# Re-timing the attention steps of a fused attention and sparse-FFN kernel, with its loads, stores and last layernorm

**Profiler page.** The page is one execution under the profiler, slowest core; times in us unless marked ns, Lnnn a source line. Parts: engine busy times, 40 slices in busy tenths (PEclk is TensorE's granted clock), DMA queues, the critical chain, the costliest instruction groups (busy, mean ns, idle before and its releaser), DMA issues.

```text
span 3048.0 us, 30735 instructions; the slowest of 8 cores (3030.1 to 3048.0 us)
## 1 busy us (share of the span) xinstructions
PE 2701.8 (89%) x12294; PEld 1234.7 (41%) x12544; DVE 1005.2 (33%) x1122; ACT 521.4 (17%) x743; POOL 120.9 (4%) x231
## 2 busy tenths in 40 slices
PE   0067869788999999999999999996999999999996
PEld 0033334333444444444444444443444444444442
DVE  5646567677233323332333233322001101002002
ACT  3344456554000000000000000000000000000000
POOL 3000000000000000000000000000000000000000
PEclk9998889889999999999999999998999999999998
DMA  9999978778688651452353233012946747757632
GB/s 177 166 169 207 198 221 204 188 207 223 178 216 185 113 104 41 84 97 54 72 104 61 57 76 76 15 48 96 318 184 226 272 176 244 259 191 246 237 138 83
DMA packets 78828, 473.39 MB, mean 155 GB/s; under 512 B 8672, under 2 KB 8672, under 8 KB 50016
## 3 DMA queue, kind: packets, MB, share of 16 engines
q1 hardware_dynamic: 41392, 302.04, 29.5%
q0 software_dynamic: 32688, 135.81, 26.7%
q10 hardware_dynamic: 4608, 33.56, 3.6%
HBM read 506.50 MB, written 125.83 MB: 207 GB/s over the span
## 4 chain that ended last, share of the span: by engine, by line
PE 78%; DMA 8%; ACT 5%; DVE 5%; issue 3%; ACTq 0%; DVEq 0%; SPq 0%; POOLq 0%
PE ps L445 29%; PE ps L419 25%; PE ps L416 24%; DMA xt<-x 7%; ACT u L611 1%; DVE yt L512 1%; ACT u L605 1%; DVE st6a L501 1%; DVE S L496 1%; ACT vst L642 1%; ACT vst L653 1%; DVE S L471 1%; DMA hsb<-hsd 0%; PE ps L390 0%; DMA eye_s<-eye 0%
## 5 line engine op out<-in xcount | busy, mean ns | idle before, releaser
L419 PE MATMUL ps<-vT,wpk 128*128 128x512 bf16 x4096 | 1571.4, 384 | 11.4 <-ACT vT L662 1.7
L416 PE MATMUL ps<-vT,wpk 128*128 128x512 bf16 x3928 | 1507.7, 384 | 1.5 <-DVE h L528 1.5
L445 PE MATMUL ps<-wdb,hsb 128*128 128x512 bf16 x4014 | 882.8, 380 | 28.5 <-DMA hsb<-hsd 24.2
L445 PEld LDWEIGHTS ps<-wdb,hsb 128*128 128x128 bf16 x4096 | 401.4, 98 | 509.9 <-issue 28.5
L416 PEld LDWEIGHTS ps<-vT,wpk 128*128 128x128 bf16 x4096 | 405.1, 99 | 498.5 <-issue 42.4
L419 PEld LDWEIGHTS ps<-vT,wpk 128*128 128x128 bf16 x4096 | 405.0, 99 | 493.3 <-issue 36.7
L528 DVE TENSOR_TENSOR h<-sg,ps 128x512 bf16<-128x512 f32 x256 | 175.3, 685 | 1099.2 <-ACT sg L674 1097.5
L674 ACT ACTIVATE sg<-ps 128x512 f32<-128x512 f32 x256 | 152.4, 597 | 1345.7 <-PE ps L419 1345.3
L714 DVE BATCH_NORM_STATS2 st6z<-zb 128x6 f32<-128x512 f32 x64 | 43.1, 689 | 755.2 <-ACT zb L700 755.2
L390 PE MATMUL ps<-eye_s,vst 128*128 128x128 bf16 x256 | 28.0, 296 | 278.0 <-ACT vst L653 278.0
L700 ACT COPY zb<-ps 128x512 f32<-128x512 f32 x64 | 37.0, 584 | 803.8 <-PE ps L445 803.8
(11 more groups left out here) (54 smaller groups left out, 747.0 us busy)
## 6 DMA issues: line engine op xcount, KB each, us to landing
wdb<-wdc SPq DMA_DIRECT2D x64, 2048.0 KB, 9.4
wpk<-guc SPq DMA_DIRECT2D x96, 1024.0 KB, 9.3
wpk<-gu POOLq DMA_DIRECT2D x80, 512.0 KB, 13.0
hsd<-h SPq DMA_DIRECT2D x64, 512.0 KB, 8.4
wdc<-wd POOLq DMA_DIRECT2D x64, 512.0 KB, 15.8
hsb<-hsd SPq DMA_DIRECT2D x32, 1024.0 KB, 12.6
guc<-gu POOLq DMA_DIRECT2D x48, 512.0 KB, 164.0
xt<-x ACTq DMA_DIRECT2D x16, 1024.0 KB, 21.1
```

The costliest lines, as they stand in the source:

```text
L416: t.matmul(gp[q % 3], wp[:, 256 * k:256 * k + 128], mv, start=(k == 0), stop=(k == KT - 1), skip_group_check=True)
L419: mm = t.matmul(pp[q % 3], wp[:, 256 * k + 128:256 * k + 256], mv, start=(k == 0), stop=(k == KT - 1), skip_group_check=True)
L445: mm = t.matmul(z, hsb[sc][:, c * G + rt * 128:c * G + rt * 128 + 128], wdb[n % NWB][:, c * HD + q * 512:c * HD + q * 512 + 512], start=(s ...
```

**Starting point.**

- time, median of 3 runs (lowest to highest): 3038.09 us (3037.33 to 3038.92)
- the profiled execution's own time: 3049.59 us
- its span on the slowest core (core 4): 3048.0 us
- spans of all 8 cores: 3030.1 to 3048.0 us
- PE busy with matmuls: 2701.8 us, 89% of the span
- DVE busy, ACT busy: 1005.2 us (33%), 521.4 us (17%)
- DMA, whole span: 473.39 MB, mean 155 GB/s

**Computes.**

```python
x = x + _layernorm(attn(_layernorm(x)))         # attn: x @ (Wr + Wc) + bias over the last axis (2048)
x = x + _layernorm(ffn(_layernorm(x)))
# Wr[i, j] = w0[i] * dv0 ** (j - i),  Wc[i, j] = w1[j] * dv1 ** (j - i)  for j >= i, else 0
# ffn: h = silu(x @ w_gate) * (x @ w_up)        w_gate, w_up: 2048 x 8192
#      keep of each 4 neighbours of h the 2 with the largest |h|
#      out = h_sparse @ w_down                  w_down: 8192 x 2048
```

**Change tried.** The steps of tiles 4 to 15 are laid into slots by a running clock of 6.9 us a slot and 7 us for a unit's mask, in place of 4.8 us of step cost a slot, and the transposes of a tile are put at least 11 us of that clock behind its last step. The DVE and ACT steps that come before the first slot now go on to `SC0` of tile 4. Two more `x` buffers are added (one of them in the sixth weight buffer, until tile 3 is done), `y` is written in place of `x`, and the casts on POOL's queue begin when the first four `x` tiles have landed. The loads of `x` and the stores of `y` move from ACT's queue to SP's. For tiles 0 to 3 the statistics of the attention's layernorm come from a sum on DVE and a square on ACT. Five loads of phase B (`wdb` 0, `hsb` 0 to 3) are issued before the last three units' work, and the others are put in another order. The last layernorm's scaling and addition are one DVE operation by halves, and the shift is added by ACT (`finish`). The last tile is stored in two halves by SP.

```diff
@@ -56,31 +56,59 @@
 def tile_steps(i):
     out = [(i, C0)]
-    if i > 0 and i != NG:
+    if i > 0:
         out += [(i - 1, YY), (i - 1, VV)]
     out += [(i, SC1), (i, MW), (i, MB)]
     if i + 1 < NT:
         out += [(i + 1, FR)]
     out += [(i, SC0), (i, TT), (i, ST), (i, R2)]
-    if i == NG - 1 or i == NT - 1:
+    if i == NT - 1:
         out += [(i, YY), (i, VV)]
     return out
-LEAD = [(0, FR)] + [s for i in range(NG) for s in tile_steps(i)]
+STEPS = [(0, FR)] + [s for i in range(NT) for s in tile_steps(i)]
+NLEAD = STEPS.index((NG, SC0)) + 1
+LEAD = STEPS[:NLEAD]
+PERIOD, MASK = 6.9, 7.0
 AT = [[] for _ in range(NSLOT)]
 TRAN = [[] for _ in range(NSLOT)]
-_t = 0.0
-for _i in range(NG, NT):
-    for _s in tile_steps(_i):
-        _slot = int(_t / 4.8)
-        AT[_slot].append(_s)
+STORED = [[] for _ in range(NSLOT)]
+_t, _q, _rest = 0.0, 0, STEPS[NLEAD:]
+while _rest:
+    _t = max(_t, PERIOD * (_q + 1) + 1.2) + 0.7 + (MASK if _q % 4 == 3 else 0.0)
+    while _rest and _t + COST.get(_rest[0][1], 0.0) <= PERIOD * (_q + 2) + 3.0:
+        _s = _rest.pop(0)
+        _t += COST.get(_s[1], 0.0)
+        AT[_q].append(_s)
         if _s[1] == VV:
-            TRAN[_slot + 2].append(_s[0])
-        _t += COST.get(_s[1], 0.0)
+            TRAN[int((_t + 11.0) / PERIOD) + 1].append(_s[0])
+            STORED[_q + 1].append(_s[0])
+    _q += 1
 for _g in range(1, NG):
     for _i in range(4 * _g, 4 * _g + 4):
-        assert any(_i in TRAN[_s] for _s in range(4 * K0 * _g + 1)), (_g, _i)
+        assert any(_i in TRAN[_s] for _s in range(4 * K0 * _g)), (
+            _g, _i, [q for q in range(NSLOT) if _i in TRAN[q]])
...
+def x_buf(i):
+    return i if i < 4 else (i - 4) % 3
+X_PREV = {i: (i - 4 if i < 7 else i - 3) for i in range(4, NT)}
...
+        xt += [AA("xt2", D, F32, R1 + 32768), AA("xt3", D, F32, R3 + 5 * 8192)]
...
+            def load_x(i):
+                if i >= 4:
+                    y.wait_ge(s_v, 6 * (X_PREV[i] + 1))
+                    b = x_buf(i)
+                    y.wait_ge(d_y[b], 16 * sum(x_buf(j) == b for j in range(i)))
+                y.dma_start(out=xt[x_buf(i)][:, :],
+                            in_=x_d[i * 128:i * 128 + 128, :]).then_inc(d_x[x_buf(i)], 16)
+            def store_y(i):
+                y.wait_ge(s_y, 2 * i + 1)
+                y.dma_start(out=y_d[i * 128:i * 128 + 128, :],
+                            in_=xt[x_buf(i)][:, :]).then_inc(d_y[x_buf(i)], 16)
+            load_x(0)
             y.dma_start(out=cpk[:, :], in_=cpk_d[:, :]).then_inc(d_c, 16)
             y.dma_start(out=dvb[:, :], in_=dv_d[:, :]).then_inc(d_c, 16)
             y.dma_start(out=eye[:, :], in_=eye_d[:, :]).then_inc(d_c, 16)
+            for i in range(1, 4):
+                load_x(i)
...
+                if n == NWP - 1:
+                    y.wait_ge(s_v, 6 * NG)
+                    y.wait_ge(d_y[3], 16)
...
+            for n in range(NWP - 1):
+                load_w(n)
+            for i in range(3):
+                store_y(i)
+                load_x(i + 4)
+            store_y(3)
+            for u in range(NU):
+                for r in range(4):
+                    q = 4 * u + r
+                    n = q + NWP - 1
+                    if n < NLW:
+                        load_w(n)
+                    for i in STORED[q]:
+                        if i >= 4:
+                            store_y(i)
+                    for i in STORED[max(q - 2, 0)]:
+                        if i >= 4 and i + 3 < NT:
+                            load_x(i + 3)
+                    if r == 1 and u:
+                        store_h(u - 1)
+                if u == NU - 3:
+                    load_wd(0)
+                    for sc in range(4):
+                        load_hs(0, sc)
+            load_wd(1)
+            load_wd(2)
+            store_h(NU - 1)
+            load_hs(0, 4)
+            load_hs(0, 5)
+            load_wd(3)
+            load_hs(0, 6)
+            load_hs(0, 7)
+            load_wd(4)
...
+            i = NT - 1
+            for c in range(2):
+                y.wait_ge(s_oa, 2 * i + c + 1)
+                y.dma_start(out=out_d[i * 128:i * 128 + 128, c * HD:(c + 1) * HD],
+                            in_=zb[:, 3 * D + c * HD:3 * D + (c + 1) * HD]
+                            ).then_inc(d_ol, 16)
             for i in range(4):
-                y.wait_ge(d_o[i], 16 * NG)
+                y.wait_ge(d_o[i], 16 * (NG - (i == 3)))
+            y.wait_ge(d_ol, 32)
...
-            p.wait_ge(d_x[0], 16)
+            for i in range(4):
+                p.wait_ge(d_x[i], 16)
...
+                    if i < NG:
+                        v.scalar_tensor_tensor(S1[:, :], S0[:, :], 1.0, S1[:, :],
+                                               ALU.mult, ALU.add,
+                                               accum_out=sa[:, i:i + 1]).then_inc(s_att, 1)
+                    else:
+                        v.tensor_tensor(S1[:, :], S0[:, :], S1[:, :],
+                                        ALU.add).then_inc(s_att, 1)
+                elif step == ST and i >= NG:
...
-                    if i:
-                        v.wait_ge(s_v, 6 * i)
-                        v.wait_ge(d_y, 16 * i)
-                    v.scalar_tensor_tensor(yt[:, :], S1[:, :], ra[:, i:i + 1],
-                                           xt[i % 2][:, :], ALU.mult, ALU.add,
+                    v.wait_ge(s_r2, rsq2(i + 1, 0))
+                    xy = xt[x_buf(i)][:, :]
+                    v.scalar_tensor_tensor(xy, S1[:, :], ra[:, i:i + 1], xy,
+                                           ALU.mult, ALU.add,
                                            accum_out=sy[:, i:i + 1]).then_inc(s_y, 1)
-                    v.tensor_tensor(cs[:, i:i + 1], mva[:, 2 * i:2 * i + 1],
...
-                v.scalar_tensor_tensor(bz[:, i:i + 1], mvz[:, 2 * i:2 * i + 1],
-                                       rz[:, i:i + 1], cs[:, i:i + 1],
-                                       ALU.mult, ALU.add).then_inc(s_o, 1)
-                v.wait_ge(s_o, 3 * i + 1)
-                v.tensor_scalar(z, z, rz[:, i:i + 1], bz[:, i:i + 1],
-                                ALU.mult, ALU.subtract).then_inc(s_o, 1)
-                v.wait_ge(s_o, 3 * i + 2)
-                v.wait_ge(d_yb[i % 2], 16 * (i // 2 + 1))
-                v.tensor_tensor(z, z, yb[i % 2][:, :], ALU.add).then_inc(s_o, 1)
+                for c in range(2):
+                    zc = z[:, c * HD:(c + 1) * HD]
+                    if c == 0:
+                        v.scalar_tensor_tensor(nbz[:, i:i + 1], mvz[:, 2 * i:2 * i + 1],
+                                               rz[:, i:i + 1], ncs[:, i:i + 1],
+                                               ALU.mult, ALU.subtract,
+                                               reverse1=True).then_inc(s_o, 1)
+                        v.wait_ge(d_yb[i % 2], 16 * (i // 2 + 1))
+                    v.scalar_tensor_tensor(zc, zc, rz[:, i:i + 1],
+                                           yb[i % 2][:, c * HD:(c + 1) * HD],
+                                           ALU.mult, ALU.add).then_inc(s_o, 1)
...
+                    if i < NG:
+                        s.activation(nma[:, c], sa[:, c], AF.Copy,
+                                     scale=-1.0 / D).then_inc(s_r2, 1)
+                        s.wait_ge(s_r2, rsq2(i, 1))
+                        s.activation(habs[:, :], S1[:, :], AF.Square, bias=nma[:, c],
+                                     accum_out=qa[:, c]).then_inc(s_r2, 1)
+                        s.wait_ge(s_r2, rsq2(i, 2))
+                        s.activation(la[:, c], qa[:, c], AF.Ln, bias=ln_eps,
+                                     scale=1.0 / D).then_inc(s_r2, 1)
+                    else:
+                        s.activation(la[:, c], mva[:, 2 * i + 1:2 * i + 2], AF.Ln,
+                                     bias=ln_eps).then_inc(s_r2, 1)
+                    s.wait_ge(s_r2, rsq2(i + 1, -1))
...
+            def finish(i):
+                for c in range(2):
+                    zc = zb[:, (i % 4) * D + c * HD:(i % 4) * D + (c + 1) * HD]
+                    s.wait_ge(s_o, 3 * i + 2 + c)
+                    s.activation(zc, zc, AF.Identity,
+                                 bias=nbz[:, i:i + 1]).then_inc(s_oa, 1)
...
+                        if hf == 1 and rt >= 2 and q == 0:
+                            finish(4 * g + rt - 2)
                 if hf == 1:
+                    finish(4 * g + 2)
                     rsqrt_z(4 * g + 3)
+                    finish(4 * g + 3)
     return nc
```

More of the change, by code:

```diff
@@ L64, in tile_steps, with att, rsq2 @@
     out += [(i, SC0), (i, TT), (i, ST), (i, R2)]
-    if i == NG - 1 or i == NT - 1:
+    if i == NT - 1:
         out += [(i, YY), (i, VV)]
     return out
-LEAD = [(0, FR)] + [s for i in range(NG) for s in tile_steps(i)]
+STEPS = [(0, FR)] + [s for i in range(NT) for s in tile_steps(i)]
+NLEAD = STEPS.index((NG, SC0)) + 1
+LEAD = STEPS[:NLEAD]
+PERIOD, MASK = 6.9, 7.0
```

(109 more changed lines are left out.)

11 lines of the change are left out of this document (removed).

**Outcome.** New time over old: 0.9824, so faster.

The changed kernel takes 2986.77 us (median; 2984.77 to 2987.09 us) against 3038.51 us for the kernel before on the same chip: ratio 0.9824, 95% interval 0.9807 to 0.9842, so 1.8% faster. The forecast was 2928 us: the sign was right, but the gain, 51.7 us, was about half of the 110 us forecast, and a change of less than 2% counts here as the same, to which the prediction gave a chance of 0.02. Executions in which a die ran slower at a lower granted clock are left out of ratios, ranges and rows, and for the run e1_lead_order, whose profile has such a die, cores 4 to 7 alone are read.

The account below looks back on a forecast made before the run. The prediction took full DMA engines to bound the first 800 us, at about 694 us of transfers. Gains of 85 there, 20 at the jump to phase B and 5 at the end sum to 110 us: 2928 us, range 2890 to 2975.

Parts of the forecast that it names:

- the 110 us forecast: Whole kernel: gains of 85 us before 800 us, 20 at the jump to phase B and 5 at the end.
- PE starves in the first 800 us: First 800 us: PE loses about 286 us, nearly all waiting for the normalised tile it transposes, 278.0 us in 16 waits.
- the later transposes would find their tile ready: First 800 us, after the lead: the time table and early x tiles let transposes find their tile ready; no separate size.
- the sum of 85 us for the first 800 us: First 800 us: gain of at most 106 us by the transfer limit, less 20 us, so 85 us expected.
- the 694 us of transfers: Work done at 800 us: its DMA transfers, bytes unchanged, can't end before about 694 us; gain at most 106 us.
- 20 us were taken off: First 800 us: weight loads go only six buffers ahead, so the queue isn't always full; 20 us less gain.
- The first dense matmuls, expected near 125 us: Start of the kernel: first dense matmuls near 125 us where they started near 180.
- The jump to phase B: Between phases: PE's 24.2 us wait for phase B's first load mostly goes, a gain of 20 us.
- The end: Last tiles: two DVE passes become one of about 2.4 us, with an ACT pass and smaller last store; gain about 5 us.
- The way to a slower kernel: Slots from 24 on: late attention steps delay h, loads behind waiting stores cost the gain; about 3050 us, slower given 0.03.

Follow-up runs that it names:

- e1_lead_order: Changed kernel with SyncE's early y stores and x loads laid between the first five weight loads, and last y loads ahead of output stores: 2975.59 us, ratio 0.9775.

**Why the gain was half of the forecast.**

The main cause: until the 24th slot (a slot is one weight chunk against one group of 512 rows, and the 24th is the last in which the first group takes a freshly cast chunk) the kernel is bound by its transfers, and the change leaves their bytes as they are. Before and after, the DMA engines have about 400 us of work up to there (405 and 402 us, from shares of 0.95 to 0.99), so the 24th slot could hardly end sooner: 417.8 us before, 404.4 after. When half of the cast work alone was left out, it ended at 359.1 us, 45 us sooner, with all orders and waits unchanged, and the kernel took 2944.3 us instead of 2986.8. At the end of the 88th slot this run stood 79.6 us ahead of the kernel before, near the 85 forecast for this part; the changed kernel stood 36.2 ahead. When instead the first matmul was brought 30 us forward by another order of the loads and stores, the 24th slot moved 2.2 us, and the last cast landed 16 us later. An early start is worth next to nothing there. PE waits for weights (47.9 us on the core read) instead of for its tile, at a granted clock of 0.87 of 2.4 GHz.

Point by point:

- That PE starves in the first 800 us for the tile that it transposes was right: this wait fell from 278.0 to 166.1 us. That the later transposes would find their tile ready was right in the first 24 slots (47.3 us to 0), and nearly so in slots 25 to 88 (60.1 to 13.6).
- The step that failed is the sum of 85 us for the first 800 us: the 694 us of transfers in them were taken as one pool, which left room for 106 us, and 20 us were taken off for a queue that isn't always full. By the end of the 88th slot the gain was 36.2 us. The sum holds two errors. The first: the pool is not one. Up to the 24th slot the engines are already full (405 us of work in 417.8, room for 13 us, and 13.4 us were won), and behind it they were 0.76 busy, while SyncE stood 458.8 us in 62 waits for PE to free a weight buffer; idle time there can't be lent to the first 24 slots. The second: behind the 24th slot the sum left the waits that would remain of PE at nothing. By transfers and PE's rate alone some 68 us were to be had there, and 22.8 were won (next point). Floors taken at each place where PE needs a certain byte would have given 13 + 68 = 81 us, hardly less than the 85; it took the remaining waits as well to see the 36.2.
- Behind the 24th slot the time table, which gives the attention steps of tiles 4 to 15 their slots, did what it was meant to. The next 64 slots took 502.3 us instead of 525.1, and 524.8 with the old table put back alone. At full rate a unit of four slots takes 27.6 us, so 64 slots need 442 us, and the transposes of 8 tiles, 1.9 us each, about 15 more: 457 us. On the core read here 35.5 us of the rest are still waits: 21.9 for `h`, which now stands behind attention steps in VectorE's and ScalarE's program order, and 13.6 for the tile.
- The first dense matmuls, expected near 125 us, came at 156.8. Tile 0's `y` store stood behind five weight loads, and `x` tile 4 needed its buffer; with the order changed the first matmul came at 125.3 us. This miss cost almost nothing, because with that order the transfers took it back (2.2 us were left at the 24th slot).
- The jump to phase B, forecast at 20 us: 22.4 us (the gap went from 22.6 to 0.2 us). Right.
- The end, forecast 5 us shorter, became 1.9 us longer. The passes are as short as forecast (2.48 us against 1.36 + 2.30), but the last `y` loads stood behind output stores that wait for ScalarE's new pass. With these loads issued ahead of the stores the end took 23.3 us instead of 29.4 on the same cores, so the step forgot the queue, not the arithmetic.
- The way to a slower kernel, attention steps that delay `h` and loads that stand behind a waiting store, exists but is small here: 34.4 us of waits for `h`, and a queue order that seems to bind only once the casts are halved. Two of its premises were off: PE waits in every slot, and not in every third, for the `h` of three slots before, and VectorE was far from full in slots 25 to 88, with 295.5 us busy in 500. With the `x` loads three places later it did come: ScalarE stood up to 67.8 us for a tile, and the kernel took 3009.5 us.

Two things stay open. With half of the casts left out and the early order, the first matmul came 37 us sooner than with the casts halved alone (132.0 instead of 168.8 us) and the 24th slot only 1.4 us; the trace shows a load of `x` in SyncE's queue that waits 35 us for a store to land, with weight loads behind it (29.1 us of PE's time at once, of 34.4 us of waits for weights), but no run with this block alone removed shows that it was all of it. And whether the 35.5 us of waits left in slots 25 to 88 can be had was not tried.

**What to carry to other kernels.**

Work out the transfer floor for each hand-over (here: the 24th weight chunk), not for a long stretch with a mean share under 1; a start that comes sooner than this floor only changes the name of the wait. Then set PE's own rate, and the waits that will remain, against what is left of each stretch. An engine's queue of loads and stores is a program too: a load that reuses a buffer waits for the store of that buffer to land, and all behind it wait along. When work is moved from one engine to another at the end of a pipeline, look at who else waited for the old engine's semaphore, and in which queue.

**What the runs showed of the hardware.**

- Under full DMA engines a 1 MB store is slow: tile 0's `y` took 26 us and a later one 58.4 us to land, with a median of 26.0 up to the 24th slot. The casts together land no sooner when they are begun 20 us earlier (the last at 371 us instead of 366, mean of the 8 cores). The Trainium skill, "DMA: Bandwidth & Descriptors", section "Bandwidth", has 6.15 us of DMA-engine time for a 1 MB load into SBUF on one core with its pair's other core idle; no run here shows that case.
- The casts from DRAM to DRAM are dear: leaving half of them out (12 MB written and 24 MB read less) took the engines' work up to the 24th slot from 402 to 298 us.
- Starvation costs twice. In the 24 slots the granted clock was 0.87 of 2.4 GHz in the changed kernel and 0.98 with halved casts, a mean between the levels of 1.2 and 2.4 GHz; the same 835 instructions were busy 189.27 and 175.94 us. Before both stretches PE had been idle but for transposes, and in the changed kernel it went on with waits of up to 12.5 us, with halved casts of up to 3.8 us.
